# Mamba and mixture-of-experts kernel: the two layer normalisations of the Mamba part move from GpSimd to ScalarE, and the pieces of side work are placed anew

**Profile.** How to read it: one execution, slowest core, us unless ns; L and a number is a source line. 1 busy time by engine, 2 the same in 40 slices (tenths; PEclk the granted TensorE clock), 3 DMA queues, 4 the chain that set the end, 5 groups by cost and what they waited for, 6 DMA issues and landing times. The chain is left out here.

```text
span 3188.6 us, 51709 instructions
## 1 busy us (share of the span) xinstructions
PE 2900.4 (91%) x17184; PEld 2302.7 (72%) x17184; DVE 2572.2 (81%) x3608; ACT 2033.6 (64%) x3312; POOL 2008.5 (63%) x2069
## 2 busy tenths in 40 slices
PE   5799998999999999989998639999999999999998
PEld 2677777777777777777777528888888888888886
DVE  0899999999999999999999747777777777777765
ACT  4788887888888788878886434444444444444443
POOL 3787888788878887887886414444444444444444
PEclk8999999999999999999999969999999999999999
DMA  1134233433333233334323510000000000000000
GB/s 38 36 75 85 59 74 73 87 67 70 77 78 70 65 87 67 72 75 87 64 57 80 138 33 14 20 19 18 18 19 18 19 20 20 20 21 21 27 14 20
DMA packets 67298, 161.38 MB, mean 51 GB/s; under 512 B 4128, under 2 KB 53536, under 8 KB 54240
## 3 DMA queue, kind: packets, MB, share of 16 engines
q0 software_dynamic: 13824, 100.67, 16.0%
q1 hardware_dynamic: 53216, 57.41, 5.4%
HBM read 40.62 MB, written 16.78 MB: 18 GB/s over the span
## 5 line engine op out<-in xcount | busy, mean ns | idle before, releaser
L648 DVE TENSOR_TENSOR_SCAN stage<-stage,bx_ps 128x512 f32<-128x512 f32 x1024 | 1219.6, 1209 | 151.9 <-PE bx_ps L682 104.6
L1128 POOL TENSOR_TENSOR stage<-stage 128x512 f32<-128x512 f32 x256 | 336.4, 1314 | 730.7 <-DVE stage L1402 440.8
L374 POOL TENSOR_SCALAR stage<-u_t,bc 128x512 f32<-128x512 f32 x1024 | 715.2, 794 | 103.0 <-PE bx_ps L682 101.5
L682 PE MATMUL ht_ps<-ident,stage 128*128 128x128 f32 x4096 | 625.2, 275 | 93.0 <-DVE y_acc L634 66.0
L520 ACT ACTIVATE stage<-delta,a_neg 128x512 f32<-128x512 f32 x1024 | 699.1, 718 | 13.9 <-DVE stage L648 13.7
L682 PEld LDWEIGHTS bx_ps<-ident,stage 128*128 128x128 f32 x4096 | 487.9, 142 | 259.0 <-issue 153.5
L682 PE MATMUL bx_ps<-ident,stage 128*128 128x128 f32 x4096 | 624.3, 275 | 31.9 <-POOL stage L374 31.9
L682 PEld LDWEIGHTS ht_ps<-ident,stage 128*128 128x128 f32 x4096 | 461.7, 141 | 145.2 <-DVE stage L648 92.8
L1408 DVE TENSOR_TENSOR f_a_parts<-stage,f_a_parts 128x512 fp32r<-128x512 f32 x256 | 245.9, 961 | 222.5 <-ACT f_a_parts L1209 222.4
L634 DVE SCALAR_TENSOR_TENSOR y_acc<-ht_ps,bc,y_acc 128x512 f32<-128x512 f32 x512 | 372.0, 727 | 0.9 <-PE ht_ps L682 0.9
L538 ACT ACTIVATE part<-ht_ps,bc 128x512 f32<-128x512 f32 x384 | 262.4, 683 | 124.1 <-PE ht_ps L682 124.0
(11 more groups left out here) (160 smaller groups left out, 4562.5 us busy)
## 6 DMA issues: line engine op xcount, KB each, us to landing
part_sum<-part POOLq DMA_DIRECT2D x96, 1024.0 KB, 7.0
stage<-x_between SPq DMA_DIRECT2D x32, 512.0 KB, 4.3
xs<-in_x SPq DMA_DIRECT2D x16, 512.0 KB, 8.2
xr<-in_x SPq DMA_DIRECT2D x16, 512.0 KB, 3.8
x_between<-xr SPq DMA_DIRECT2D x16, 512.0 KB, 2.9
out<-stage SPq DMA_DIRECT2D x16, 512.0 KB, 2.9
w_in<-in_w_in SPq DMA_DIRECT2D x1, 1024.0 KB, 5.8
stage<-in_w_gate SPq DMA_DIRECT2D x1, 1024.0 KB, 8.2
```

Of the source, the lines that this page charges most:

```text
L374: nc.gpsimd.tensor_scalar(v[:, n % 2, j], u_t[:, par, j], bc[:, par, j, n:n + 1], 1.0, ALU.mult, ALU.mult).then_inc(v_ready, 1)
L648: nc.vector.tensor_tensor_scan(h[:, n % 2, i], da[:, n % 2, i], bx_ps[i][:, :], 0.0, ALU.mult, ALU.add).then_inc(scan_done, 1)
L682: last = nc.tensor.transpose(out[:, i * P:(i + 1) * P], b, ident[:, :])
L1128: nc.gpsimd.tensor_tensor(aw[:, k], a[:, k], rw_all[:, par, k], ALU.mult).then_inc(aw_step, 1)
```

**Starting point.**

| | us |
|---|---|
| median of 3 runs | 3194.44 (3191.27 to 3198.13) |
| the profiled execution | 3190.37 |
| its span in the trace | 3188.6 |
| VectorE busy in the span | 2572.2 (81%) |
| TensorE busy | 2900.4 (91%) |
| ScalarE busy | 2033.6 (64%) |
| GpSimd busy | 2008.5 (63%) |

**Task.**

```python
x = x + layernorm(mamba(layernorm(x)))
x = x + layernorm(ffn(layernorm(x)))      # 8 experts with LoRA, top 2; not touched

def layernorm(x, eps=1e-5):
    m, v = mean(x), var(x)                # over the last axis
    return (x - m) / sqrt(v + eps)

def mamba(x):
    xc, z = split(x @ W_in.T)             # 512 each
    xc = silu(causal_conv4(xc) + conv_b)
    dBC = xc @ W_x.T
    delta = softplus(dBC[..., :64] @ W_dt.T + b_dt)
    Bm, Cm = dBC[..., 64:80], dBC[..., 80:96]
    hs = scan(exp(delta * A), delta * Bm * xc)   # 16 states, along the positions
    y = einsum(hs, Cm) + Dp * xc
    return y * silu(z) @ W_out.T
```

**Modification.** ScalarE now applies both normalisations as x * rstd + shift. The shift is -mean * rstd, which a small VectorE operation writes over the mean, once for each tile and normalisation, two units behind the piece that makes rstd. GpSimd keeps the residual addition. Many piece numbers change, one chunk's state 1 goes to VectorE and its state 2 to ScalarE, and the fifth of the accumulating DMAs is issued one state later.

```diff
--- before.py
+++ after.py
@@ -29,11 +29,11 @@
 ER, FC = E * R, FF // P
 EPS = 1e-5
 
-SHARED = ((0, 1, 6, 7, 9, 12, 14), (0, 1, 6, 7, 9, 12, 14), (0, 1, 6, 7, 9, 12, 14), (0, 1, 6, 7, 9, 12, 14))
+SHARED = ((0, 1, 6, 7, 9, 12, 14), (0, 2, 6, 7, 9, 12, 14), (0, 1, 6, 7, 9, 12, 14), (0, 1, 6, 7, 9, 12, 14))
 TURNS = len(SHARED[0])
 DIRECT = 1
 LATER = tuple(k for k in range(TURNS) if k != DIRECT)
-SUM_AT = (6, 9, 11, 12, 14, 16)
+SUM_AT = (6, 9, 11, 12, 15, 16)
 LAG = 1
 YS, PS, SUMS = DC * (NS - TURNS), DC * TURNS, len(LATER)
 LORA_SCALE = 2.0
@@ -160,6 +160,8 @@
         st_done = sem("st_done")
         mv_done = sem("mv_done")
         rstd_done = sem("rstd_done")
+        shift_done = sem("shift_done")
+        shift2_done = sem("shift2_done")
         xn_done = sem("xn_done")
         xn_tp = sem("xn_tp")
         xn_t_ready = sem("xn_t_ready")
@@ -220,30 +222,30 @@
 
         PIECES = UNITS + 2
 
-        XN_FLIP = (1, 2)
+        XN_FLIP = (2, 4)
         ACC_FLIP = (6, 7, 8, 9)
-        X_IN, Z_IN = ((10, 13, 16, 20), (49, 52, 56, 58))
-        OUT = (18, 19, 22, 23, 25, 26, 27, 28)
-        DT_IN = (30, 31, 33, 35)
+        X_IN, Z_IN = ((10, 13, 16, 20), (49, 52, 56, 59))
+        OUT = (18, 19, 22, 24, 26, 27, 28, 29)
+        DT_IN = (28, 29, 31, 33)
         DT = (36, 39, 42, 45)
-        BC_IN = (37, 39, 40, 42)
-        U_FLIP = (45, 48, 51, 54)
+        BC_IN = (38, 40, 41, 43)
+        U_FLIP = (45, 47, 51, 54)
 
         XN_COPY, IN_COPY = ((4, 5), 1)
         SILU, DT_COPY, BC_COPY = (28, 35, 43)
         SOFTPLUS = (37, 40, 43, 46)
-        U_COPY = (45, 48, 50, 55)
-        O_COPY = (22, 29)
+        U_COPY = (45, 48, 50, 54)
+        O_COPY = (24, 31)
         RSTD, RSTD2 = (46, 39)
 
-        GATE = (11, 12, 13, 15)
+        GATE = (11, 12, 13, 17)
         CONV = ((16, 17, 18), (19, 20, 21), (22, 23, 24), (26, 27, 28))
 
         Y1 = (6, 7, 8, 9)
-        DELTA = (43, 46, 49, 52)
-        STATS, NORM = ((30, 33, 35, 37), (53, 55, 57, 62))
-        STATS2 = (27, 28, 31, 35)
-        NORM2 = (5, 6, 7, 8)
+        DELTA = (45, 48, 51, 57)
+        STATS, NORM = ((26, 29, 31, 33), (53, 55, 57, 63))
+        STATS2 = (27, 28, 32, 35)
+        NORM2 = (4, 6, 7, 8)
 
         def behind(m, q):
 
@@ -323,13 +325,6 @@
                     pool.wait_ge(delta_ready, DC * s + c + 1)
                     nc.gpsimd.tensor_tensor(u[:, c], delta[:, par, c], xc[:, par, c], ALU.mult).then_inc(u_ready, 1)
 
-            def norm(s, q):
-                if q in NORM:
-                    j = NORM.index(q)
-                    pool.wait_ge(rstd_done, s + 1)
-                    nc.gpsimd.tensor_scalar(xs[:, j], xs[:, j], mv[:, j, 0:1], rstd[:, j:j + 1],
-                                            ALU.subtract, ALU.mult).then_inc(xn_done, 1)
-
             def tail(s, par, q):
                 if q in GATE:
                     c = GATE.index(q)
@@ -340,11 +335,6 @@
 
 
             def residual(s, q):
-                if q in NORM2:
-                    j = NORM2.index(q)
-                    pool.wait_ge(rstd2_done, s + 1)
-                    nc.gpsimd.tensor_scalar(o[:, j], o[:, j], mv2[:, j, 0:1], rstd2[:, j:j + 1],
-                                            ALU.subtract, ALU.mult).then_inc(yn_done, 1)
                 if q == 8:
                     pool.wait_ge(yn_done, TT * (s + 1))
                     pool.wait_ge(xr_loaded, 16 * (s + 1))
@@ -380,8 +370,6 @@
                             prep(m + 1, 1 - par, q)
                         if edge not in (0, 1):
                             residual(m - 2, q)
-                        if ahead:
-                            norm(m + 2, q)
                     add_parts(m, n)
                     if n == 0 and not first:
                         add_parts(m - 1, NS)
@@ -394,11 +382,7 @@
                                     base=0, pattern=[[-1, P]], channel_multiplier=1).then_inc(ident_ready, 1)
             pool.wait_ge(loaded, ALL_LOADED)
             for q in range(PIECES):
-                norm(0, q)
-            for q in range(PIECES):
                 prep(0, 0, q)
-            for q in range(PIECES):
-                norm(1, q)
             over_tiles(SEQS, main)
             add_parts(SEQS - 1, NS)
             for q in range(DC * NS):
@@ -421,6 +405,20 @@
                     nc.scalar.activation(lnv[:, :], mv[:, :, 1], ACT.Ln, bias=eps[:, 0:1]).then_inc(lnv_done, 1)
                     act.wait_ge(lnv_done, s + 1)
                     nc.scalar.activation(rstd[:, :], lnv[:, :], ACT.Exp, scale=-0.5).then_inc(rstd_done, 1)
+                if q in NORM:
+                    j = NORM.index(q)
+                    act.wait_ge(rstd_done, s + 1)
+                    act.wait_ge(shift_done, s + 1)
+                    nc.scalar.activation(xs[:, j], xs[:, j], ACT.Identity, bias=mv[:, j, 0:1],
+                                         scale=rstd[:, j:j + 1]).then_inc(xn_done, 1)
+
+            def residual(s, q):
+                if q in NORM2:
+                    j = NORM2.index(q)
+                    act.wait_ge(rstd2_done, s + 1)
+                    act.wait_ge(shift2_done, s + 1)
+                    nc.scalar.activation(o[:, j], o[:, j], ACT.Identity, bias=mv2[:, j, 0:1],
+                                         scale=rstd2[:, j:j + 1]).then_inc(yn_done, 1)
 
             def prep(s, par, q):
                 if q in XN_COPY:
@@ -560,6 +558,8 @@
                             nc.scalar.preload_act_table_set("natural_log_exp_and_others")
                         if ahead:
                             norm(m + 2, DC * n + i)
+                        if edge not in (0, 1):
+                            residual(m - 2, DC * n + i)
                 if not last:
                     for q in range(UNITS, PIECES):
                         prep(m + 1, 1 - par, q)
@@ -581,8 +581,12 @@
             for t in range(UNITS - DC - LAG, UNITS):
                 if shared(t // DC, t % DC):
                     scaled(SEQS - 1, 1, t // DC, t % DC)
+            for q in range(UNITS):
+                residual(SEQS - 2, q)
             for q in range(PIECES):
                 tail(SEQS - 1, 1, q)
+            for q in range(UNITS):
+                residual(SEQS - 1, q)
 
         @block.vector
         def _(dve):
@@ -599,6 +603,10 @@
                     dve.wait_ge(st_done, TT * s + j + 1)
                     pass_waits(dve, dve_passed)
                     nc.vector.bn_aggr(mv[:, j], stats[:, j]).then_inc(mv_done, 1)
+                if q == RSTD + 2:
+                    dve.wait_ge(rstd_done, s + 1)
+                    nc.vector.scalar_tensor_tensor(mv[:, :, 0], mv[:, :, 0], -1.0, rstd[:, :],
+                                                   ALU.mult, ALU.mult).then_inc(shift_done, 1)
 
             def tail(s, par, q):
                 for c in range(DC):
@@ -618,6 +626,10 @@
                     dve.wait_ge(st2_done, TT * s + j + 1)
                     pass_waits(dve, dve_passed)
                     nc.vector.bn_aggr(mv2[:, j], stats2[:, j]).then_inc(mv2_done, 1)
+                if q == RSTD2 + 2:
+                    dve.wait_ge(rstd2_done, s + 1)
+                    nc.vector.scalar_tensor_tensor(mv2[:, :, 0], mv2[:, :, 0], -1.0, rstd2[:, :],
+                                                   ALU.mult, ALU.mult).then_inc(shift2_done, 1)
 
             def add(m, par, n, i):
```

**Effect.** The kernel now needs 0.95% more time.

The changed kernel takes 3225.61 us (median, 3225.27 to 3228.75) against 3194.51 us before: ratio 1.0095, interval 1.0081 to 1.0108. It is 31 us slower, where 20 us faster was forecast.

The account below looks back on a forecast made before the run. VectorE's scan and sums were taken to set the pace. Fill and end 6 us, plus 18 us of waits less 4 us of new VectorE work, made 20 us: 3194 to 3174 us, range 3142 to 3200.

Parts of the forecast that it names:

- VectorE sets the pace and is fed by v through TensorE: Mamba tiles, 170 to 1860 us: VectorE busy 1567 of 1690 us; its scan waits for bx_ps, which needs GpSimd's v.
- GpSimd is no longer full, so v comes earlier: After the tile change, where NORM2 delays v: a quarter of VectorE's 73 us waits for bx_ps and ht_ps goes, 18 us.
- New VectorE work: Two added 128x4 operations per tile, 0.1 to 0.2 us each by VectorE's 0.16 us aggregates; 4 us in all.
- ScalarE's 128x256 operation at 0.4 us: Normalisations in the Mamba tiles, priced between ScalarE's 128x4 and 128x512 rows: some 50 us, with over 300 us free.
- Fill and end: Four normalisations after rstd at each place: GpSimd's 4.84 us becomes about 1.6 plus 0.3 for the shift; 6 us together.
- The named rival: VectorE stands at the shift for rstd, ScalarE delays decays: 28 us over 14 tiles, about 3208 us; slower overall had 0.21.

**Why the prediction was wrong.**

The prediction was that freeing GpSimd of the normalisations would make v earlier, take a quarter of VectorE's waits away and, with two savings in the fill and at the end, bring the kernel from 3194 to 3174 us. It took 3225.6 us.

**The main cause is that GpSimd, relieved of the normalisation, waits for it instead.** The residual addition stayed where it was in GpSimd's order, in the piece of unit 8, directly behind the place of the last normalisation, and that one is now done by ScalarE between its decays and scalings. GpSimd reaches the addition early and stands there 7.3 us per tile (102.2 us for 14 tiles in the stretch 300 to 1800 us); the four normalisations it had done itself had taken 5.7 us (four of 1.44). Behind the addition, in the same order, come the v of the next state and the gate and convolution work of a stretch in which GpSimd has hardly a pause, so the delay reaches TensorE (its matmuls for `bx_ps` wait 60.6 us for v instead of 20.8), then the transposes into `ht_ps` behind them, and then the scan, which waits 58.8 us for `ht_ps` instead of 29.2. With the addition alone put four units later, behind the next v, the kernel took 3197.4 us, 28.2 us less, and these two waits are at 21.4 and 33.8 us. The 7.3 us are not all loss: with the addition moved GpSimd waits 4.4 us per tile for TensorE at about the same place. The cost of the old order is that the next v starts 19.0 us behind the tile's first scan and not 13.7, as means over 13 tiles (16.0 in the kernel before).

**The second cause is the shift.** The forecast priced it at 0.1 to 0.2 us by the aggregates, which have one input. It reads two small tensors from SBUF, and while GpSimd ran its group of four v operations it was held until that group ended: 1.12 us in most tiles, in which VectorE, the engine that sets the pace, does nothing else. Put one unit later, into a pause of GpSimd, the same operation took 0.15 us and the kernel 3212.1 us, 13.5 less; with both moved it took 3183.8 us, so the two costs add up to 41.8 us. The net loss is 31 because the fill and the end save some 9 (below). The Trainium skill says in "SBUF — State Buffer", section "Who interferes with whom", that a VectorE instruction with two SBUF inputs contends with a GpSimd instruction that reads SBUF; both traces agree, 1.12 us beside the reading operations and 0.15 us without them. The other shift of the changed kernel falls beside a DMA issue of GpSimd and took 0.14 us.

**Term by term:**

- That VectorE sets the pace and is fed by v through TensorE was right, and it is why both costs show in full.
- "GpSimd is no longer full, so v comes earlier", worth 18 us: wrong in sign, and the step that failed. It counted the busy time taken off GpSimd and not the semaphore its next instruction waits for: VectorE's waits for the two banks rose from 73 to 102 us (170 to 1860 us), and the next v came later behind the tile's first scan. With both costs removed a tile takes 108.6 us against 108.4 before. With the new places and GpSimd still normalising it takes 109.0 us; measured against that, the move with both repairs gives 0.4 us per tile, some 6 us in all, and no run shows more of the 18.
- New VectorE work, 4 us: it was 15 (13.3 + 2.1 us in the stretch 170 to 1860 us).
- ScalarE's 128x256 operation at 0.4 us: 0.59 to 0.60 us as the profile counts it, so 69 us in all and not 50, and four in a row took 2.07 us, so 0.5 us each. No run shows that this size mattered; that the last of the four comes late did.
- Fill and end, 3 us each: right in kind. At the end rstd to residual addition fell from 5.2 us (1835.94 to 1841.17) to 2.7 (1871.66 to 1874.31). In the fill the first scan starts at 82.2 us instead of 88.7, 6.5 us earlier and twice the forecast. The first block of four normalisations, the only one in the forecast, gave 2.7 us (the convolution starts at 26.77 instead of 29.45). GpSimd's second block, 4.84 us and a wait for rstd directly ahead of the first v, is gone too, and v starts at 73.95 instead of 84.71. The scan gains less than v, as it then waits for the decay. Together 9 us; the kernel with both costs removed is 10.7 us faster than before.
- The named rival, VectorE waiting at the shift for rstd and ScalarE late with decays, at 3208 us: it had the place of one cost and not its cause. It happened only in the fill, where VectorE stood at the shift until rstd was there and then 2.9 us for the decay. Between the fill and the last tile VectorE never waited for rstd, and its waits for the decay fell (7.9 to 5.1 us, 170 to 1860 us). Its sum does not come out either: 28 us on top of 3194 give 3222, and 3216 with the 6 us of the fill and the end, not 3208. That these lie near the 3225.6 measured is chance.

**The new places** are not the cause of the loss, but not harmless either. Alone, with GpSimd still normalising, they made the kernel 14 us slower (3208.6 us); the move alone at the old places made it 61 us slower (3255.4 us). So with the move they win 30 us. No run shows which of the many numbers does that, and what makes up the 61 us at the old places is not shown by a run; the trace has the same wait at the residual (97.6 us), a shift of 1.31 to 2.55 us, and 2.3 us of idle time of VectorE per tile at unit 32 where the kernel before has 0.9. Putting the four dt products back behind the SiLU, the one pile-up that the trace shows on TensorE (two output projections and two dt products in the units 28 and 29), gave 5 us: VectorE's idle time there only moved on, to unit 32. With the residual addition moved it fell from 1.9 to 0.4 us per tile in the units 29 and 30, so most of it came from GpSimd's being late.

**What to carry to other kernels.**

When a piece moves from one in-order engine to another, look for the first instruction on the old engine that reads its result: the work may leave and the wait stay, and the wait can be longer than the work was. Move that reader too, behind whatever the critical path needs next from the same queue; here four units were worth 28 us, where the whole loss was 31. Before a small VectorE operation with two inputs in SBUF is priced by its size, see what GpSimd runs beside it, and place it in a pause of GpSimd.

**What the runs showed of the hardware.**

- A VectorE operation on 128x4 with two inputs from SBUF was mostly held to the end of a back-to-back group of GpSimd operations, and not only to the end of the one that ran when it came. In the changed kernel it came 0.4 to 0.5 us ahead of the third v operation's end and ended with the fourth's, 1.07 to 1.13 us, in 12 of 14 tiles; in the other two it came just as early and ended with the third's, 0.47 us. What decides between the two is not shown. With the old places GpSimd's 128x512 addition followed the group, and the shift took 1.31 us or more; in two tiles it stood through two v operations and that addition, 2.30 and 2.55 us.
- GpSimd's normalisation of 128x256, with both scalars from a tensor, took 1.21 to 1.54 us, more than its 128x512 product with one such scalar, 0.67 us from start to start. Four of ScalarE's 128x256 ones in a row took 2.07 us, so 0.5 us each.
